# Second query tile's softmax in two halves of the keys, with a minimum as the causal mask in the last phase

## Chip, cores and metric

One Trainium2 chip, eight NeuronCores, one launch. Every core runs the same program on its own rows; no core sends anything to another. The metric is the device time of the slowest core, in microseconds (us).

## What is computed

One layer on 2048 rows of 256 values in f32: a feed-forward block on the normalized rows, added with a factor 0.5; causal attention with 16 heads of 16 values, added; the feed-forward block again. Cut to the attention:

```
Q, K, V = split_heads(x @ Wq.T), split_heads(x @ Wk.T), split_heads(x @ Wv.T)
scores = einsum('bhqd,bhkd->bhqk', Q, K) / sqrt(16)
scores = where(tril(ones((s, s))), scores, -inf)
out = einsum('bhqk,bhkd->bhqd', softmax(scores), V)
out = out.transpose(0, 2, 1, 3).reshape(b, s, 256) @ Wo.T

x = x + 0.5 * ffn(layernorm(x))
x = x + attn(layernorm(x))
x = x + 0.5 * ffn(layernorm(x))
```

## The kernel before

Core r owns the rows 8i + r, 256 of them, in two tiles of 128 queries. Every core computes the first feed-forward block, keys and values for all 2048 rows, in four chunks of 512, and then attention and the second feed-forward block for its own rows. The rows are ordered so that the first query tile needs only the first 1024 keys (eight tiles of 128) and the second one all sixteen tiles; for each query tile the last eight of its key tiles hold a diagonal: in the first of them the whole 128x128 square can be masked, in each of the others a band of 19 or 20 queries, the queries ahead of the band being dead and those behind it free.

All engines walk through one list, `ORDER`, written out by `make_order`, and each does its part of every event in that order. Attention is a list of 96 steps, `STEPS`, of (query tile, group of four heads, key tile): 4 x 8 for the first query tile, 4 x 16 for the second. A step has an event `s` (TensorE: scores of four heads into one PSUM bank, keys on the partitions; ScalarE: exponential into one of four probability buffers `pr`) and, three steps later, an event `pv` (TensorE: probabilities times values, with a column of ones that gives the sum, added up in bank 1). On a diagonal step TensorE first adds a mask by a product of an identity with `ahead`. After the last key tile of a group (`acc`) ScalarE copies the sums out, `accT` turns them on TensorE into bank 0 and VectorE divides (line 1045 and 1048); `attT` and `proj` turn and project a finished tile.

The maximum that a softmax subtracts is put into the scores as three more rows of the bf16 stack `Q`: TensorE computes scores with the queries on the partitions (`max0` for the first tile, line 1214, 512 keys at a time; `max1` for the second, line 1226, 1024 keys at a time in two banks), VectorE takes the maximum (line 1021 without a mask; line 916 with the mask added), and after the last piece of a group `top` (VectorE, line 1029) finds the largest, GpSimd splits it into three bf16 parts (lines 699 to 703), and `mturn` turns them on TensorE (line 1235) into bank 0 and VectorE copies them into `Q` (line 1033). The first score step of a group waits for that copy. For the second tile the list holds all sixteen pieces of the first 1024 keys, then those of the last 1024; the group's largest comes after its four pieces of the second half. They are fed one at a time between the score steps.

The score steps alternate between banks 6 and 7 until the maxima are through; from there on, two steps go out together on banks 4 to 7. ScalarE and VectorE work strictly in the order of the list. The maxima of the first tile are done during the last two chunks of the feed-forward block.

## Time and profile before

| | us |
|---|---|
| median of 3 runs | 289.69 (288.0 to 291.67) |
| the profiled execution | 288.55 |
| its span, first to last instruction of the slowest core | 286.0 |
| spans of the eight cores | 282.8 to 286.0 |
| TensorE busy | 259.5 (91%) |
| VectorE busy | 165.8 (58%) |
| ScalarE busy | 135.4 (47%) |

The profile page shows one execution on the slowest core. Busy shares are averages over stages that have different limits; TensorE's products are pipelined, so its busy share does not mean full use. PE is TensorE's matmul, PEld its weight load, DVE VectorE, ACT ScalarE, POOL GpSimd. PEclk is the clock granted to TensorE as a share of full speed.

### The profile page before, as it was taken

What the parts mean: (1) busy time and instruction counts of PE and PEld (TensorE: products, weight loads), DVE (VectorE), ACT (ScalarE), POOL (GpSimd) and SP (SyncE); (2) the same over time, 40 slices, a digit from 0 to 9 for tenths busy, and PEclk for the clock granted to TensorE, in tenths of its full rate; (3) what the DMA queues carried; (4) which work ended last, traced back from release to release, by engine and by line L of the source; (5) the groups of instructions that cost most, each with busy time, mean ns of one, the idle gap of its engine ahead of it and who ended that gap; (6) DMA issues with size and microseconds to landing.
All of it is one profiled execution on the core that took longest, in us unless ns stands there. A gap on an engine that the chain in (4) does not pass through costs nothing.

```text
span 286.0 us, 5746 instructions; the slowest of 8 cores (282.8 to 286.0 us)
## 1 busy us (share of the span) xinstructions
PE 259.5 (91%) x2232; PEld 196.3 (69%) x2232; DVE 165.8 (58%) x435; ACT 135.4 (47%) x292; POOL 35.0 (12%) x79
## 2 busy tenths in 40 slices
PE   7699999999999999999899959989879989889993
PEld 6588988788966788866788836644434556557782
DVE  1535888454775659786577871499995751000223
ACT  2377137862236723156521274533324457778521
POOL 4002200052000060001243101200020111000100
PEclk9799999999999999999999988999977999999999
DMA  6998020699902049200089104590000000000001
GB/s 77 324 243 275 3 59 17 162 206 191 149 3 73 0 112 174 46 2 2 11 196 180 30 11 101 160 172 3 2 0 3 2 0 5 2 2 3 0 0 37
DMA packets 15818, 21.73 MB, mean 76 GB/s; under 512 B 3056, under 2 KB 14064, under 8 KB 15408
## 3 DMA queue, kind: packets, MB, share of 16 engines
q1 hardware_dynamic: 15792, 21.38, 33.6%
q8 instruction: 17, 0.28, 0.4%
q14 instruction: 9, 0.07, 0.1%
HBM read 15.48 MB, written 3.80 MB: 67 GB/s over the span
## 4 chain that ended last, share of the span: by engine, by line
PE 74%; DVE 17%; DMA 3%; ACT 3%; issue 2%; SPq 0%; DVEq 0%; ACTq 0%
PE ps L1082 28%; PE ps L1156 22%; PE ps L1270 7%; DVE mxp L1021 6%; PE ps L1255 6%; DVE ps L916 4%; DMA raw_u<-in_up_w 3%; PE ps L1214 2%; PE ps L1226 2%; PE ps L1251 2%; PE ps L1115 2%; DVE xn L903 1%; PE ps L1074 1%; DVE Q L1033 1%; PE ps L1291 1%
## 5 line engine op out<-in xcount | busy, mean ns | idle before, releaser
L838 ACT ACTIVATE pr<-ps 128x512 f32<-128x512 f32 (+3 forms) x96 | 45.5, 494 | 36.1 <-PE ps L1255 33.6
L1156 PE MATMUL ps<-wd,hT 128*128 128x256 f32 x256 | 58.1, 380 | 0.0
L1082 PE MATMUL ps<-xT,wall 128*128 128x512 f32 x192 | 52.3, 419 | 0.6 <-DVE mxp L916 0.6
L1156 PEld LDWEIGHTS ps<-wd,hT 128*128 128x128 f32 x256 | 48.0, 190 | 6.2
L916 DVE CUSTOM_DVE_ANT_0 ps<-ps,mask 128x512 f32<-128x512 f32 (+1 forms) x48 | 41.3, 879 | 3.6 <-PE ps L1226 3.5
L1082 PEld LDWEIGHTS ps<-xT,wall 128*128 128x128 f32 x192 | 36.5, 192 | 8.5 <-DVE mxp L916 0.9
L1270 PE MATMUL ps<-pr,V 128*17 128x128 f32 (+6 forms) x768 | 32.5, 259 | 2.9 <-ACT sums L845 2.8
L1255 PE MATMUL ps<-Q,K 128*128 128x128 bf16 (+6 forms) x384 | 31.5, 212 | 1.2 <-DVE Q L1033 1.1
L1255 PEld LDWEIGHTS ps<-Q,K 128*128 128x128 bf16 x384 | 22.3, 101 | 9.6 <-issue 2.7
L799 ACT ACTIVATE sd<-mv,eps_z 128x1 f32<-128x1 f32 x18 | 5.3, 295 | 44.8 <-DVE mv L978 44.8
L769 ACT ACTIVATE relu<-ps 128x512 f32<-128x512 f32 x32 | 19.1, 597 | 13.2 <-PE ps L1082 13.0
L1082 PE MATMUL ps<-wall,xT 128*128 128x264 f32 (+1 forms) x132 | 24.8, 325 | 0.2 <-issue 0.2
L1226 PE MATMUL ps<-K,Q 128*128 128x512 bf16 x64 | 20.0, 398 | 3.6 <-DVE mxp L1021 2.1
L1082 PEld LDWEIGHTS ps<-wall,xT 128*128 128x128 f32 x132 | 19.6, 189 | 2.7 <-issue 0.4
L1270 PEld LDWEIGHTS ps<-pr,V 128*17 128x17 f32 x768 | 13.8, 97 | 9.9 <-ACT pr L838 3.7
L975 DVE TENSOR_TENSOR y<-ps,moe 128x256 f32<-128x256 f32 x18 | 7.6, 424 | 21.6 <-PE ps L1156 21.1
L1021 DVE TENSOR_REDUCE mxp<-ps 128x1 f32<-128x1024 f32 x16 | 18.4, 1216 | 3.1 <-PE ps L1226 3.1
L716 ACT ACTIVATE hT<-relu 128x512 f32<-128x512 f32 x32 | 19.6, 624 | 0.0
L1045 DVE RECIPROCAL inv<-ps 128x4 f32<-128x4 f32 x8 | 1.4, 180 | 29.6 <-PE ps L1277 29.6
L1082 PE MATMUL ps<-xT,wp 128*128 128x512 f32 (+1 forms) x72 | 15.4, 366 | 1.9 <-DVE Q L1033 1.1
L1082 PEld LDWEIGHTS ps<-xT,wp 128*128 128x128 f32 x72 | 11.6, 194 | 5.1 <-issue 2.1
L688 POOL TENSOR_TENSOR parts<-rest,parts 128x512 bf16<-128x512 f32 x8 | 9.1, 1160 | 48.3 <-ACT parts L811 48.3
(107 smaller groups left out, 317.4 us busy)
## 6 DMA issues: line engine op xcount, KB each, us to landing
k_parts_d<-parts SPq DMA_DIRECT2D x8, 384.0 KB, 4.0
K<-k_parts_d SPq DMA_DIRECT2D x4, 768.0 KB, 8.1
raw_x<-in_xT SPq DMA_DIRECT2D x8, 256.0 KB, 7.4
K<-ones SPq DMA_DIRECT2D x4, 512.0 KB, 6.1
K<-k_parts_d SPq DMA_DIRECT2D x4, 512.0 KB, 10.2
raw_u<-in_up_w SPq DMA_DIRECT2D x4, 256.0 KB, 7.8
wd<-in_down_w SPq DMA_DIRECT2D x1, 1024.0 KB, 10.3
x<-in_x SPq DMA_DIRECT2D x2, 512.0 KB, 6.9
```

The lines of the kernel that those rows point to most:

```text
L688: nc.gpsimd.tensor_tensor(parts[:, n % 2, 2], rest[:, n % 2], parts[:, n % 2, 1], ALU.subtract).then_inc(part_l, 1)
L716: nc.scalar.activation(hidden(c)[:, u % IC], relu[:, u % 2], ACT.Square).then_inc(hid_done, 1)
L769: nc.scalar.activation(relu[:, u % 2], ps[:, bank_of(event), :], ACT.Relu).then_inc(relu_done, 1)
L838: nc.scalar.activation(pr[:, e % NPR, :, q0:P], ps[:, bank_of(event), :].rearrange("p (j q) -> p j q", j=G)[:, :, q0:P], ACT.Exp, scale=SC ...
L916: return nc.vector.tensor_tensor_reduce(scores, scores, mask[:, first:first + w], 1.0, LOWEST, ALU.add, ALU.max, dst)
L975: nc.vector.tensor_tensor(y[:, k], ps[:, bank_of(event), 0:D], moe[:, k], ALU.add).then_inc(y_summed, 1)
L1021: last = nc.vector.tensor_reduce(mxp[:, 1, h, 0:1], scores, AX.X, ALU.max)
L1082: mm = nc.tensor.matmul(dst, lhs(a, k), rhs(b, k), start=(n == 0), stop=(n == 3 * len(chunks) - 1))
L1156: mm = nc.tensor.matmul(ps[:, bank_of(ring), 0:D], hid[:, i, P * j:P * j + P], wd[:, i, :], start=(i == 0), stop=(i == IC - 1))
L1226: mm = nc.tensor.matmul(ps[:, BANKS[event][c], :], Q[:, 1, h, :], K[2 * s + c][:, h, :], start=True, stop=True)
L1255: mm = nc.tensor.matmul(ps[:, bank_of(event), j * P + q0:j * P + P], K[kt // TC][:, h, P * (kt % TC):P * (kt % TC) + P], Q[:, t, h, q0:P], ...
L1270: mm = nc.tensor.matmul(ps[32 * j:32 * j + DH + 1, 1, P * g + q0:P * g + P], V[:, kt, G * g + j, :], pr[:, e % NPR, j, q0:P], start=(kt == ...
```

## The change

The second query tile is worked in two phases, so that attention has three phases of 32 steps: the first tile; the second tile with the first 1024 keys (nothing is masked there); the second tile with the last 1024 keys. Each phase has its own maximum, over its 1024 keys, and the `max1` pieces are 512 keys wide. In the list come first all pieces of the second phase, group by group, then all of the third, one piece to a score step. The second phase's sums are copied to `att_first`; a `factor` exp(scale x (phase's maximum - larger of the two)) is computed for both (three operations on VectorE, one on ScalarE), `scale_first` scales the second phase's sums, and the third phase's are scaled, added and divided. In the third phase the mask product on TensorE is gone: VectorE takes the minimum of the exponentials and `allowed` (0 or 3e38), on the whole square or on the band, and the value products wait for it. `allowed` is built by eight operations in the event `keep` in the second phase. The steps go out two at a time from the start, on banks 4 to 7; the lag is four steps, and there are six probability buffers. `max1` uses the banks 2 and 3. The diff, cut to its core (`first_query`, `last_query` and the release table change in form alone):

```diff
-NPR = 4
+NPR = 6
...
+PHASES = 3
+LATE = PHASES - 1
+RUN = 2
+LAG = 4
...
+def own_tile(f):
+    return min(f, OT - 1)
+def first_key(f):
+    return TILES if f == LATE else 0
+def diagonal(f):
+    return f != 1
...
+    def maxima(f):
+        steps, pieces, turns = [], 0, []
+        early = f == 0
+        for s, g, j, k in itertools.product(range(2 if early else 1), range(NG), range(G), range(1 if early else 2)):
+            steps.append(("max", G * g + j, s) if early else ("max", f, G * g + j, k))
+            pieces += 1
+            while turns and turns[0][0] <= pieces:
+                g1 = turns.pop(0)[1]
+                steps.append(("mturn", f, g1))
+                if f == LATE:
+                    steps.append(("scale_first", g1))
+            if s + k == 1 and j == G - 1:
+                steps.append(("top", f, g))
+                if f == LATE:
+                    steps.append(("factor", g))
+                turns.append((pieces + TURN_AFTER, g))
         for at, g in turns:
 
-            steps += [("pause", t)] * (at - pieces) + [("mturn", t, g)]
+            steps += [("pause", f)] * (at - pieces) + [("mturn", f, g)]
+            if f == LATE:
+                steps.append(("scale_first", g))
             pieces = at
...
+    early, late = maxima(0), maxima(1) + maxima(LATE)
...
+    steps = [(f, g, first_key(f) + n) for f in range(PHASES) for g in range(NG) for n in range(TILES)]
     done = 0
 
-    def score(n, run=1):
+    def score(n):
 
         nonlocal done
-        for i in range(n):
-            if i % run == 0:
-                for e in range(done, min(done + run, len(steps))):
+        for i in range(done, done + n):
+            if i % RUN == 0:
+                for e in range(i, min(i + RUN, len(steps))):
                     add(("s", e))
-            if done >= LAG:
-                add(("pv", done - LAG))
-                t, g, kt = steps[done - LAG]
-                if kt == CORES * (t + 1) - 1:
-                    add(("acc", t, g))
-                elif kt == 1 and NG * t + g:
-                    add(("accT", t - (g == 0), (g - 1) % NG))
-                elif (t, g, kt) == (1, 0, 3):
+            if i >= LAG:
+                add(("pv", i - LAG))
+                f, g, kt = steps[i - LAG]
+                at = kt - first_key(f)
+                if at == TILES - 1:
+                    add(("acc", f, g))
+                elif at == 1 and NG * f + g:
+                    add(("accT", f - (g == 0), (g - 1) % NG))
+                elif (f, g, at) == (1, 0, 3):
                     add(("attT", 0))
-                elif (t, g, kt) == (1, 0, 5):
+                elif (f, g, at) == (1, 0, 5):
                     add(("proj", 0))
-                elif (t, g, kt) == (1, 1, 3):
+                elif (f, g, at) == (1, 2, 3):
+                    add(("keep",))
+                elif (f, g, at) == (1, 1, 3):
                     add(("turn", "a", NC, 0))
                     statistics("a", NC)
-            done += 1
+        done += n
...
+    score(2)
     add(("turn", "b", end, 1))
-    score(3)
+    score(2)
     for w in range(KC):
         add(("k", end, w))
-        score(1)
+        score(2)
     add(("k2", end, 0))
-    score(1)
     add(("k2", end, 1))
     add(("stack", end))
     for j in range(TC):
         values(end, (j,))
         score(1)
-        if j % 2:
-            feed(late, 1, "max1")
-    left = NG * CORES - done
-    pieces = T1_AFTER - TC // 2
-    for n in range(pieces):
-        score((n + 1) * left // pieces - n * left // pieces)
         feed(late, 1, "max1")
     while late:
         score(1)
         feed(late, 1, "max1")
-        score(1)
-    paired = done
-    score(len(steps) - done + LAG, 2)
+    score(len(steps) - done + LAG)
...
+    rings = {"up": (2, 3), "k": (2, 3), "max0": (2, 3), "max1": (2, 3), "down": (4, 5), "v": (4, 5), "moe": (6, 7), "max0m": (6, 7)}
+    used = {2: 0, 4: 0, 6: 0, 8: 0}
...
+        elif e[0] == "s" or e[0] == "v" and e[1] >= NC - 2:
+            banks[e] = (4 + used[8] % 4,)
+            used[8] += 1
...
+                    if e == 4:
+                        act.wait_ge(x_done, NT)
...
+                elif kind == "factor":
+                    g = what[0]
+                    act.wait_ge(below_ready, 2 * (g + 1))
+                    nc.scalar.activation(factor[:, :, G * g:G * g + G], below[:, :, G * g:G * g + G], ACT.Exp,
+                                         scale=SCALE).then_inc(factor_ready, 1)
...
+                    f, h, k = what
+                    v_.wait_ge(max1_full, MAX1[event] + 1)
+                    scores = ps[:, bank_of(event), :]
+                    dst = mxp[:, f, h, k:k + 1]
+                    last = masked_max(scores, CH * k, CH, dst) if f == LATE else nc.vector.tensor_reduce(dst, scores, AX.X, ALU.max)
                     last.then_inc(max1_free, 1)
...
+                    if t == LATE:
+                        v_.wait_ge(qk_done, GROUP_END[LATE - 1, g])
...
+                elif kind == "s" and STEPS[what[0]][0] == LATE:
+                    e = what[0]
+                    f, g, kt = STEPS[e]
+                    n = kt - first_key(f)
+                    q0, q1 = first_query(n), last_query(n)
+                    v_.wait_ge(exp_done, e + 1)
+                    if e == GROUP_END[LATE - 1, NG - 1]:
+                        v_.wait_ge(allowed_ready, TILES)
+                    band = pr[:, e % NPR, :, q0:q1]
+                    keep = allowed[:, n, q0:q1].rearrange("p (a q) -> p a q", a=1)
+                    nc.vector.tensor_tensor(band, band, keep.broadcast_to([P, G, q1 - q0]), ALU.min).then_inc(masked, 1)
+                elif kind == "keep":
+                    for n in range(TILES):
+                        q0, q1 = first_query(n), last_query(n)
+                        nc.vector.tensor_scalar(allowed[:, n, q0:q1], ahead[:, n, q0:q1], 0.0, HIGHEST,
+                                                ALU.is_ge, ALU.mult).then_inc(allowed_ready, 1)
...
+                    f, g = what
+                    v_.wait_ge(acc_turned, NG * f + g + 1)
+                    heads = ps[:, 0, 0:P].rearrange("p (j r) -> p j r", j=G)[:, :, 0:DH + 1]
+                    group = slice(G * g, G * g + G)
+                    summed = heads
+                    if f == 1:
+                        nc.vector.tensor_copy(att_first[:, group], heads).then_inc(acc_read, 1)
+                        continue
+                    if f == LATE:
+                        summed = att_late[:]
+                        v_.wait_ge(first_scaled, g + 1)
+                        if g:
+                            v_.wait_ge(att_ready, g)
+                        nc.vector.tensor_tensor(summed, heads, spread(factor[:, 1, group], DH + 1), ALU.mult).then_inc(acc_read, 1)
+                        v_.wait_ge(acc_read, NG * f + g + 1)
+                        link(nc.vector.tensor_tensor(summed, summed, att_first[:, group], ALU.add))
+                        v_.wait_ge(att_turned, 1)
+                    link(nc.vector.reciprocal(inv[:], summed[:, :, DH]))
+                    nc.vector.tensor_tensor(att[:, DH * G * g:DH * G * (g + 1)].rearrange("p (j d) -> p j d", j=G), summed[:, :, 0:DH],
+                                            spread(inv[:], DH), ALU.mult).then_inc(att_ready if f == LATE else acc_read, 1)
+                elif kind == "factor":
+                    g = what[0]
+                    group = slice(G * g, G * g + G)
+                    v_.wait_ge(top_ready, NG * LATE + g + 1)
+                    link(nc.vector.tensor_tensor(m_both[:], mcol[:, 1, group], mcol[:, LATE, group], ALU.max))
+                    for k in range(2):
+                        nc.vector.tensor_tensor(below[:, k, group], mcol[:, 1 + k, group], m_both[:], ALU.subtract).then_inc(below_ready, 1)
+                elif kind == "scale_first":
+                    g = what[0]
+                    group = slice(G * g, G * g + G)
+                    v_.wait_ge(factor_ready, g + 1)
+                    v_.wait_ge(acc_read, NG + g + 1)
+                    nc.vector.tensor_tensor(att_first[:, group], att_first[:, group], spread(factor[:, 0, group], DH + 1),
+                                            ALU.mult).then_inc(first_scaled, 1)
...
+                    added = f == 0
+                    if added:
...
+                    if f == LATE:
+                        pe.wait_ge(masked, e - GROUP_END[LATE - 1, NG - 1] + 1)
+                    else:
+                        pe.wait_ge(exp_done, e + 1)
```

## Rows read from the trace of the kernel before

**Rows 1.** Spans and granted clock: the slowest core, and the first die's median.

```profile
core 5: 286.0 us, clock 0.976
...
die 0 (median of its cores): 284.1 us, clock 0.982
```

**Rows 2.** Stretch: length, busy us of PE, PEld, DVE, ACT, POOL; PEclk, DMA, GB/s.

```profile
184.50:211.50 27.00, 22.29 (x297) 11.26 (x296) 26.84 (x36) 8.24 (x21) 0.99 (x5) 0.99 0.35 60
211.50:236.00 24.50, 23.02 (x312) 12.49 (x312) 15.48 (x29) 12.30 (x25) 2.98 (x15) 0.87 0.01 2
236.00:262.40 26.40, 23.83 (x555) 16.49 (x553) 1.75 (x7) 20.54 (x47) 0.73 (x1) 1.00 0.01 3
```

**Rows 3.** Chain of waits, 184 to 224 us: start, length, what; x is the count.

```profile
184.47 11.39 DVE mxp L1021 x10
...
204.25 1.12 DVE ps L916
...
205.43 1.12 DVE ps L916
...
210.75 0.71 DVE Q L1033
...
221.18 0.43 PE ps L1226 x2
...
221.84 0.34 PE ps L1270 x8
...
223.07 1.06 PE ps L1291 x4
```

**Rows 4.** Timeline, VectorE, 88 us: masked maxima of 512; start, length, what.

```profile
88.82 0.73 DVE L916 CUSTOM_DVE_ANT_0 ps<-ps,mask 128x512 f32<-128x512 f32 x1
89.47 0.14 DVE L916 DVE_READ_ACCUMULATOR2_ANT mxp<- 128x1 f32 x1
89.47 0.73 DVE L916 CUSTOM_DVE_ANT_0 ps<-ps,mask 128x512 f32<-128x512 f32 x1
```

**Rows 5.** Timeline, VectorE, 206 us: from a group's largest to the next piece.

```profile
206.65 0.16 DVE L1029 TENSOR_REDUCE mcol<-mxp 128x4 f32<-128x8 f32 x1
...
207.07 1.22 DVE L916 CUSTOM_DVE_ANT_0 ps<-ps,mask 128x1024 f32<-128x1024 f32 x1
```

**Rows 6.** Timeline, TensorE: step 48, and one group's pairs of steps from 246 us.

```profile
230.33 0.40 PE L1255 MATMUL ps<-Q,K 128*128 128x128 bf16 x4
...
246.48 0.62 PE L1255 MATMUL ps<-Q,K 128*128 128x128 bf16 x8
247.03 0.63 PE L1270 MATMUL ps<-pr,V 128*17 128x128 f32 x16
247.59 0.39 PE L1251 MATMUL ps<-ahead,ident 128*128 128x512 bf16 x1
...
248.40 0.63 PE L1270 MATMUL ps<-pr,V 128*17 128x128 f32 x16
248.96 0.21 PE L1251 MATMUL ps<-ahead,ident 128*128 128x76 bf16 x1
...
249.50 0.63 PE L1270 MATMUL ps<-pr,V 128*17 128x128 f32 x16
```

**Rows 7.** Timeline, TensorE, 244 us: the first product after a group's sums.

```profile
244.64 0.41 PE L1270 MATMUL ps<-pr,V 128*17 128x128 f32 x8 [1.22 <-ACT sums L845]
```

**Rows 8.** Groups by line and shape: count | busy us, mean ns | idle before.

```profile
L1270 PE MATMUL ps<-pr,V 128*17 128x128 f32 x384 | 19.2, 288 | 2.8 <-ACT sums L845 2.8
...
L1270 PE MATMUL ps<-pr,V 128*17 128x20 f32 x64 | 1.9, 189 | 0.1
...
L960 DVE TENSOR_SCALAR ahead<-queries,need 128x19 bf16<-128x19 f32 x3 | 1.0, 385 | 0.0
```

**Rows 9.** Busy time, one stretch: core 0 first, core 5 second; columns as in rows 2.

```profile
211.50:218.30 6.80, 6.16 (x96) 3.41 (x95) 6.05 (x12) 4.26 (x8) 1.00 (x5) 1.00 0.01 4
...
211.50:218.30 6.80, 6.80 (x67) 3.35 (x67) 4.16 (x8) 3.15 (x6) 0.99 (x5) 0.53 0.00 1
```

159 lines of the change are left out of this document (65 added, 94 removed).

## The prediction

> **What bounds the kernel now.** I read four views. First the spans by core: the profiled core took 286.0 us, the median core of the other die 284.1 [rows 1]. The 1.9 us between them has one cause that can be seen: in the stretch from 211.5 to 218.3 us this core's TensorE was granted 0.53 of full speed, its 1.2 GHz level, and core 0 in the same stretch 1.00, the 2.4 GHz level [rows 9]. Then the busy time by stretch. The reader is to see three stages of the attention that have three different limits [rows 2]. From 184.5 to 211.5 VectorE is busy 26.84 of 27.0 us; from 211.5 to 236 it has 15.48 of 24.5 and TensorE works 23.0; from 236 to 262.4 VectorE has 1.75, and TensorE and ScalarE share the work. The chain of waits says the same: ten unmasked maxima in a row, 11.39 us, carry it from 184.47, then the masked ones [rows 3]. The cause is in the order: the first score step of the second tile needs the maximum over all 2048 keys of its four heads, so most of the sixteen unmasked maxima (1024 wide) and the first group's masked ones stand before it. Only 18 of the 96 steps (14 to 31) run as cover meanwhile. After 236 VectorE has nothing left to do.
>
> So 24.7 us of VectorE time are idle after 236 and 9.0 between 211.5 and 236, while 27 us are bound by it. Spreading the maxima is what could be won. The question is what the spreading costs.
>
> **Part by part.** The anchor is 184.5 us, where the value products of the last chunk are over. Before, steps 0 to 12 have been issued there; after it, by the new order, 0 to 13: two tiles' scores go out together and only one 512-wide maximum per step stands between, so one score step more (0.27, half of the pair from 246.48 to 247.03 [rows 6]) stands against four maximum products fewer. I take the same time.
>
> *Maxima.* 32 of 1024 keys become 64 of 512. Masked ones start 1.18 apart at 1024 [rows 3] and 0.65 apart at 512 [rows 4]: 0.53 a half, 0.12 fixed. An unmasked one at 1024 takes 11.39/10 = 1.14, so at 512 it is 1.14 - 0.53 = 0.61. VectorE pays 16 x (2 x 0.61 - 1.14) + 16 x (2 x 0.65 - 1.18) = 1.3 + 1.9 = 3.2 us. The Trainium skill (VectorE: DVE Perf Modes, The TRN2 errata) says that every instruction pays a fixed latency of its own, against many small tiles, and gives (N + 151)/0.96 ns. By it the 32 extra instructions would cost 5.0 us, an estimate from that page, not 3.2, and the time 289.8, not 288.0; the rows show part of the fixed latency overlapped.
>
> *Added on VectorE.* The largest of four heads, the larger of the two maxima and the two differences to it: four small operations a group. In the rows the small reduction, the reciprocal and the product between 206.65 and 207.07 take 0.42 together, 0.14 each [rows 5]. Four turned maxima more: 0.71 each [rows 3]. Reading and scaling the first half's sums: 0.15 each; joining the halves: two operations, 0.3. The 32 minima: the first of a group covers 512 elements, 0.07 fixed (1.14 less two halves of 0.53) plus 0.53 = 0.6; the seven others 80, by the same terms 0.15 to 0.20, taken 0.16; together 1.7 a group. Building the mask to take the minimum with: eight operations, between 0.14 [rows 5] and 0.385 [rows 8] each, 1.1 to 3.1; I take 2.0, near the middle, because their inputs are long there.
>
> *Removed on TensorE.* The 32 mask products of the last phase. Between the start of a pair's scores and of what follows lie 0.81 and 0.54 for the first two masked pairs of a group, 0.55 for a full pair without mask [rows 6]; so the wide mask product costs about 0.25 and, as an estimate from the second pair, which has fewer columns, a narrow one 0.05: 0.6 a group, 2.4 in all.
>
> *New waits.* The probabilities' products wait for the minimum, not the exponential; the minimum stands in VectorE's queue ahead of later maxima, which wait behind it for ScalarE. ScalarE waits for the factor's differences with the next exponentials behind it; the four steps of lag cover that wait (four steps are 4 us there). GpSimd splits four maxima more, used eight steps later. Two further waits on ScalarE (exponential 4, and the gate's scaling at the end) guard memory that the two added probability buffers share; what they wait for is over long before. No DMA is added or moved; SyncE's events keep their order. The four extra sums read by ScalarE are barriers: before, the first product after one waited 1.22 us [rows 7]. Now two tiles' scores go out ahead of it and ScalarE goes on, so I take 0.3.
>
> *The sum by groups of eight steps.* TensorE for a masked group: scores 0.81 + 0.54 [rows 6] + 0.42 + 0.36 (the last two pairs shrunk likewise, an estimate) = 2.1; value products 0.34 each at full width [rows 3] down to about 0.24 (99 ns less at 20 columns [rows 8]), 2.3; eight maxima at half of 0.43 [rows 3], 1.8; two transposes 0.5: 6.7. VectorE has less, 8 x 0.61 + 1.3. But each turned maximum is followed one step later by the transpose of the sums into the same bank 0, which waits until VectorE has ended its piece (0.61) and copied (0.71), with only one value product (0.34) between: about 1.0 of stall. Hence 7.7.
> - steps 14, 15: 1.3; 16 to 31: 15.4;
> - 32 to 39, unmasked, scores 4 x 0.55, with an attention transpose: 8.3; 40 to 47, with the output projection (1.06 [rows 3]) and five maxima: 9.1. That is 218.6 us at step 48.
> - 48 to 55: now VectorE sets the pace. Eight masked maxima 5.2, their read-outs 0.3, largest and factor 0.6, turn 0.71, sums and scaling 0.3, mask building 2.0: 9.1.
> - 56 to 63: VectorE 7.1, TensorE 7.3 and 0.6 of stall: 7.9.
> - 64 to 71: VectorE 7.1 + 1.7 of minima + 0.5 of waits for exponentials: 9.3.
> - 72 to 79: five maxima, minima, factor, join: 7.0.
> - 80 to 95, no maxima: scores 1.5, values in pairs 2.1, barrier 0.3, twice 3.9: 7.8; the last exponential, minimum and product: 1.0.
>
> 184.5 + 34.1 + 42.1 = 260.7 us, against 262.4 before. With the unchanged tail of 286.0 - 262.4 = 23.6 the span is 284.3, 1.7 less. The profiled execution took 288.55, 2.55 more than its span, and the median of the runs is 1.14 above that: 284.3 + 2.55 + 1.14 = 288.0 us.
>
> So VectorE's work after 184.5 grows from 44.1 us [rows 2] to some 64 (more by: halving 3.2, turned maxima 2.9, largest 0.6, factors 1.8, reading and scaling 1.2, joining 1.2, minima 6.8, mask 2.0), and most of the 11.7 us won by step 48 (the 49th step was at 230.3 [rows 6], now 218.6) is given back between 48 and 79.
>
> **The rivals.**
> *Faster: the order hides VectorE.* The stalls at bank 0 vanish because the maxima run two pieces ahead, mask building costs 1.1, and the exponentials are always there. Then groups 16 to 47 save 3.8, 48 to 79 save 0.9 + 0.8 + 0.5: end at 254.7, time 282.0, 2.7% faster. For it: two banks of maxima are a buffer of 1.2 us, as long as one stall. Against it: the copy and the transpose share one bank whatever runs ahead.
>
> *Slower: VectorE's small instructions cost their whole duration.* If nothing overlaps, a masked piece is 0.73 + 0.14 [rows 4], less 0.03 between them: 0.84, not 0.65. 32 x 0.19 = 6.1; minima, factors and mask building the same way about 3: end at 269.8, time 297.1, 2.6% slower. It decides when other operations stand between the pieces, since only neighbours of the same kind overlapped in rows 4; after step 64 two minima stand between every two pieces. This is also what the rule of the Trainium skill on the fixed latency (same page and section) would make of it.
>
> *The clock.* Core 5 was at 1.2 GHz from 211.5 [rows 9], after TensorE had stood still for the turned maximum of 210.75 [rows 3]; at half speed 7 us of its work cost up to 3.5. Between 48 and 79 TensorE has 5 to 7 us of work in 9, in small pieces with pauses. A fall there gives 291.5, no change by the measure. The Trainium skill (TensorE: Matmul & The Clock Gate, A second HAM failure mode) tells of short pauses at cycling PSUM banks that make the clock go back and forth; the trace has one such fall on one core of the two compared.
>
> *It does not do what it says:* the second tile's steps start no earlier, because pieces of maxima stay ahead of them in TensorE's order. Then step 48 stays at 230.3 us and the end comes 10 us later than before. The order puts the first turned maximum twelve steps ahead of its use, so I give it little.
>
> **How the numbers follow.** Forecast (gain nearly given back, within 2%) 0.40; clock fall (within 2%) 0.12; faster rival 0.26; slower rival 0.19; no earlier start 0.03. A measurement of this kernel can tell about 2% from no change. Faster by more than that: 0.26; within: 0.52; slower: 0.22. The likeliest is 288.0, its own range 284 to 292. The range for 8 in 10 reaches to the faster rival's 282 and to 296, just short of the slower one's 297.1, since both hold more than one in ten.
>
> **What the new profile would show.** Step right: step 48's first exponential near 218 us; VectorE busy over 90% from there to about 250; unmasked maxima 0.61 apart where VectorE has no other work; waits of TensorE for VectorE's copy of the turned maximum before each transpose of the sums. Wrong: VectorE idle there (faster), masked pieces over 0.75 apart (slower), granted clock under 0.9 between 220 and 255. The sum is wrong as a whole if the end of the attention lies outside 255 to 269.

## The result and the profile after

| | before | after |
|---|---|---|
| median | 289.84 us (20 runs) | 292.48 us (20 runs) |
| ratio after to before | | 1.0089, 95% interval 1.0063 to 1.0115 |
| the profiled execution | 288.55 | 290.09 |
| its span on the slowest core | 286.0 (core 5) | 288.3 (core 6) |
| span, mean of the eight cores | 284.25 | 286.5 |
| VectorE busy | 165.8 | 186.6 |

Slower by 0.9%, where the forecast was 288.0 us, 0.6% faster; 292.48 still lies between the forecast's 282 and 296. The medians are of all runs, the ratio leaves out those that stand over 1.5% above their kernel's fastest or had one die at a lower clock. The profiled execution of the change was the fastest of its 20. Spans and mean granted clock of the cores, after:

```profile
core 0: 284.9 us, clock 0.976
core 1: 288.0 us, clock 0.962
...
core 6: 288.3 us, clock 0.973
...
die 0 (median of its cores): 285.9 us, clock 0.973
```

It is not one unlucky core: die 0's median went from 284.1 [rows 1] to 285.9. Busy time by the same stretches as [rows 2], with the same columns, on core 6:

```profile
184.50:211.50 27.00, 22.46 (x364) 12.84 (x366) 20.28 (x39) 11.52 (x29) 2.99 (x15) 0.94 0.36 61
211.50:236.00 24.50, 22.46 (x322) 12.53 (x319) 18.74 (x61) 13.68 (x30) 2.17 (x11) 1.00 0.01 2
236.00:262.40 26.40, 21.48 (x400) 12.91 (x403) 23.18 (x87) 13.53 (x39) 3.69 (x16) 0.94 0.01 2
```

VectorE's 26.84, 15.48 and 1.75 us became 20.28, 18.74 and 23.18, together 62.2 where the prediction had some 64. The work was spread, and the stretch in which VectorE had been idle is now the one that it fills. The granted clock (the number before the DMA share) is 0.94 in the first and the last stretch: two falls.

The exponentials on ScalarE give the pace of the 96 steps. Timeline of ScalarE after, core 0 (start, length, what): the exponentials that begin with steps 16, 48, 64 and 80, and the last pair, 94 and 95; then, on the slowest core (6), those of steps 16 and 48:

```profile
185.12 1.08 ACT L860 ACTIVATE pr<-ps 128x512 f32<-128x512 f32 x2 [1.38 <-PE ps L1333]
...
219.12 2.21 ACT L860 ACTIVATE pr<-ps 128x512 f32<-128x512 f32 x4
...
234.47 1.08 ACT L860 ACTIVATE pr<-ps 128x512 f32<-128x512 f32 x2 [0.71 <-PE ps L1333]
...
252.01 1.09 ACT L860 ACTIVATE pr<-ps 128x512 f32<-128x512 f32 x2 [1.74 <-PE ps L1333]
...
259.82 0.43 ACT L860 ACTIVATE pr<-ps 128x152 f32<-128x152 f32 x2 [0.59 <-PE ps L1333]
```

```profile
186.46 1.08 ACT L860 ACTIVATE pr<-ps 128x512 f32<-128x512 f32 x2 [1.38 <-PE ps L1333]
...
222.78 2.21 ACT L860 ACTIVATE pr<-ps 128x512 f32<-128x512 f32 x4
```

The same steps 16 and 48 before, on core 0 and on core 5:

```profile
188.87 0.60 ACT L838 ACTIVATE pr<-ps 128x512 f32<-128x512 f32 x1 [1.21 <-PE ps L1255]
...
228.09 1.68 ACT L838 ACTIVATE pr<-ps 128x512 f32<-128x512 f32 x3 [0.35 <-PE ps L1255]
```

```profile
189.08 0.60 ACT L838 ACTIVATE pr<-ps 128x512 f32<-128x512 f32 x1 [1.21 <-PE ps L1255]
...
230.76 1.68 ACT L838 ACTIVATE pr<-ps 128x512 f32<-128x512 f32 x3 [0.34 <-PE ps L1255]
```

Read in this way for every core and kernel they give the account on which the rest stands. An interval is the time between the starts of two exponentials (step 95 of the new order is taken as the middle of the last pair; where a row of the timeline merges several steps, the start of the instruction itself is taken). Cores without a fall of the clock or a stop of TensorE (both shown below) in an interval agree within about 0.05 us, so one number stands for them. The last column is the time from the first exponential of all to the end of the span, mean of the eight cores.

| us | 16 to 48 | 48 to 64 | 64 to 80 | 80 to 95 | first exponential to end |
|---|---|---|---|---|---|
| before, seven cores | 39.22 | 11.46 | 10.00 | 9.62 | 117.03 |
| before, core 5 (early fall) | 41.68 | 11.46 | 10.00 | 9.63 | |
| after, typical core (late fall) | 33.99 | 15.35 | 17.45 | 8.01 | 119.32 |
| after, core 6 (both falls) | 36.32 | 15.35 | 17.03 | 8.24 | |
| mask on TensorE (halves alone) | 34.00 | 15.16 | 15.18 | 7.84 | 115.80 |
| minimum alone | 38.75 | 12.41 | 9.57 | 9.21 | 116.67 |
| no mask in the last phase | 33.99 | 14.94 | 14.70 | 7.52 | 114.41 |
| scores of 64 to 79 twice | 34.00 | 15.57 | 16.96 | 7.52 | 118.21 |
| minima twice | 33.99 | 15.35 | 22.18 | 9.08 | 127.11 |
| halves, keys held, later turns | 31.76 | 15.16 | 15.18 | 7.84 | 113.97 |

On a typical core the change gains 5.2 us between steps 16 and 48 and loses 3.9 and 7.45 in the next two intervals; the last gives 1.6 back. The table leaves out two ends: from the first exponential to step 16 the change gains 3.1 us (19.1 for 22.2, mean of the cores), and behind step 95 it loses 0.7 (24.9 for 24.2). With the falls on single cores that makes the loss of 2.3 in the last column.

Two stretches with a lower clock. First the late one: TensorE's waits on core 0 and, by four microseconds, its busy time and granted clock (columns of the second fence: stretch, length, PE busy, granted clock, DMA share, GB/s):

```profile
237.22 0.39 PE L1302 MATMUL ps<-K,Q 96*128 96x512 bf16 x1 [0.53 <-DVE mxp L946]
241.79 0.39 PE L1302 MATMUL ps<-K,Q 96*128 96x512 bf16 x1 [0.69 <-DVE mxp L946]
245.88 0.39 PE L1302 MATMUL ps<-K,Q 96*128 96x512 bf16 x1 [1.16 <-DVE mxp L946]
```

```profile
240.00:244.00 4.00, 3.31 (x56) 1.00 0.01 2
244.00:248.00 4.00, 2.75 (x44) 0.89 0.02 4
248.00:252.00 4.00, 3.40 (x45) 0.50 0.00 0
252.00:256.00 4.00, 3.73 (x92) 0.75 0.02 4
```

The products of the maxima wait longer and longer for a bank that VectorE has not read yet; then the granted clock is 0.50, the 1.2 GHz level. All eight cores of this execution have such a fall in the last groups; before, none had one between 220 and the end of the attention. (A further fall, between 165 and 177 us, is on every core of both kernels, with a granted clock of 0.72 or 0.86 over that stretch. The change does not touch it, and it is left out here.) The early fall is on core 6 alone. Its TensorE timeline and clock around 200 us:

```profile
199.68 0.30 PE L1359 MATMUL ps<-ident,sums 128*128 128x128 f32 x1 [1.00 <-DVE Q L1067]
200.03 0.20 PE L1329 MATMUL ps<-ahead,ident 128*128 128x80 bf16 x1
200.06 0.18 PE L1333 MATMUL ps<-Q,K 128*128 128x38 bf16 x1
201.09 0.23 PE L1333 MATMUL ps<-Q,K 128*128 128x38 bf16 x3 [0.84 <-issue]
```

```profile
200.00:202.00 2.00, 1.13 (x19) 0.81 0.00 0
202.00:204.00 2.00, 2.00 (x17) 0.50 0.03 8
```

The wait of 1.00 for VectorE's copy is the forecast stall, found on every core. The 0.84 behind it was not foreseen: it lies between the first and the second of a step's four products, where no wait stands in the program ("issue" means that the profile shows nothing that was waited for).

### The profile page after: what moved, and what is told of

It is laid out like the page before. It is cut to its first block, busy times and chain, and to the rows that moved or that the text cites. A ratio compares the mean times of both kernels' runs of the same rounds, so it can differ in the third digit from the quotient of the medians.

```text
span 288.3 us, 5892 instructions; the slowest of 8 cores (284.9 to 288.3 us)
## 1 busy us (share of the span) xinstructions
PE 257.6 (89%) x2204; PEld 196.3 (68%) x2220; DVE 186.6 (65%) x559; ACT 133.6 (46%) x300; POOL 39.2 (14%) x99
## 3 DMA queue, kind: packets, MB, share of 16 engines
HBM read 15.48 MB, written 3.80 MB: 67 GB/s over the span
## 4 chain that ended last, share of the span: by engine, by line
PE 71%; DVE 17%; issue 4%; DMA 3%; ACT 3%; POOL 1%; SPq 0%; DVEq 0%; POOLq 0%; ACTq 0%
PE ps L1160 29%; PE ps L1234 22%; DVE ps L946 5%; PE ps L1352 5%; PE ps L1333 4%; PE ps L1302 3%; DMA raw_u<-in_up_w 3%; DVE Q L1067 2%; PE ps L1193 2%; DVE xn L930 1%; PE ps L1292 1%; PE ps L1152 1%; DVE pr L1080 1%; DVE mxp L1052 1%; ACT pr L860 1%
## 5 line engine op out<-in xcount | busy, mean ns | idle before, releaser
L860 ACT ACTIVATE pr<-ps 128x512 f32<-128x512 f32 (+3 forms) x96 | 42.0, 494 | 29.0 <-PE ps L1333 28.9
L946 DVE CUSTOM_DVE_ANT_0 ps<-ps,mask 128x512 f32<-128x512 f32 x64 | 43.4, 704 | 1.5 <-PE ps L1302 1.3
L1352 PE MATMUL ps<-pr,V 128*17 128x128 f32 (+6 forms) x768 | 33.9, 262 | 1.2 <-DVE pr L1080 0.9
L1333 PE MATMUL ps<-Q,K 128*128 128x128 bf16 (+6 forms) x384 | 26.9, 211 | 1.1 <-issue 1.0
L1052 DVE TENSOR_REDUCE mxp<-ps 128x1 f32<-128x512 f32 x32 | 21.3, 688 | 8.7 <-PE ps L1302 6.9
L785 ACT ACTIVATE relu<-ps 128x512 f32<-128x512 f32 x32 | 19.1, 597 | 13.5 <-PE ps L1160 13.3
L1302 PE MATMUL ps<-K,Q 96*128 96x512 bf16 (+1 forms) x55 | 21.8, 397 | 3.3 <-DVE mxp L946 3.2
L1352 PEld LDWEIGHTS ps<-pr,V 128*17 128x17 f32 x768 | 14.4, 98 | 11.9 <-ACT pr L860 3.9
L715 POOL TENSOR_SCALAR mneg<-mcol 128x4 f32<-128x4 f32 x12 | 2.7, 222 | 108.7 <-DVE mcol L1060 108.7
```

The lines of the kernel that those rows point to most:

```text
L785: nc.scalar.activation(relu[:, u % 2], ps[:, bank_of(event), :], ACT.Relu).then_inc(relu_done, 1)
L860: nc.scalar.activation(pr[:, e % NPR, :, q0:P], ps[:, bank_of(event), :].rearrange("p (j q) -> p j q", j=G)[:, :, q0:P], ACT.Exp, scale=SC ...
L946: return nc.vector.tensor_tensor_reduce(scores, scores, mask[:, first:first + w], 1.0, LOWEST, ALU.add, ALU.max, dst)
L1052: last = masked_max(scores, CH * k, CH, dst) if f == LATE else nc.vector.tensor_reduce(dst, scores, AX.X, ALU.max)
L1302: nc.tensor.matmul(ps[:, bank_of(event), :], Q[0:r, 1, h, :], K[2 * (f - 1) + k][0:r, h, :], start=True, stop=True).then_inc(max1_full, 1)
L1333: mm = nc.tensor.matmul(ps[:, bank_of(event), j * P + q0:j * P + P], K[kt // TC][:, h, P * (kt % TC):P * (kt % TC) + P], Q[:, own_tile(f), ...
```

## The experiments

The theory after the result: the path by steps was forecast nearly right as a sum; what was wrong is the clock, twice. VectorE's pace lets TensorE pause until its clock falls late in the attention, and the forecast compared a core without an early fall with one that had it. The rivals: the minima or the halves cost more by themselves than was reckoned; or the stalls at bank 0 are no part of the path.

**1. The mask back on TensorE** (the halves alone).

```diff
-                    added = f == 0
+                    added = diagonal(f)
...
-                    if f == LATE:
-                        pe.wait_ge(masked, e - GROUP_END[LATE - 1, NG - 1] + 1)
-                    else:
-                        pe.wait_ge(exp_done, e + 1)
+                    pe.wait_ge(exp_done, e + 1)
```

> The halves alone: in the last phase the causal mask is again added to the scores by TensorE, there is no minimum and no mask to take it with. Theory A (VectorE paces steps 48 to 79, and its pauses let TensorE fall to 1.2 GHz late in the attention): VectorE loses 8.8 us of work, TensorE gets 2.4 us back. Steps 48 to 63 then go by TensorE, 7.7 us for eight instead of 8.3; 64 to 79 take 8.0 and 7.5 instead of 8.4 and 8.9; the last sixteen 9.0 instead of 9.85; the granted clock stays at 1.00 from 240 to 262 on most cores. End of the attention 257, five us earlier than with the change; ratio to the kernel before 0.987 (0.978 to 0.995). Rival B (the halves themselves are what costs, by their extra turned maxima and sums): the end stays at 260 to 262 and the ratio at 1.00 to 1.01.

Measured 0.9924 (0.9881 to 0.9968): theory A, at the upper end of what it allowed. Steps 48 to 64 took 15.16 us for 15.35, 64 to 80 took 15.18 for 17.45. No core fell between 220 and the end of the attention; core 0 from 246 to 256, where the changed kernel had 0.66:

```profile
246.00:256.00 10.00, 8.41 (x193) 1.00 0.01 4
```

So the halves alone are a gain of 0.8%, and the minima turn it into a loss.

**2. The minimum alone**, on the kernel before, for the last eight key tiles of each group of the second tile; mask building and the minimum itself as in the change.

```diff
-                    if diagonal(e):
+                    added = diagonal(e) and not by_min(e)
+                    if added:
...
-                    pe.wait_ge(exp_done, e + 1)
+                    if by_min(e):
+                        pe.wait_ge(masked, TILES * g + kt - CORES + 1)
+                    else:
+                        pe.wait_ge(exp_done, e + 1)
```

> The kernel before with the minimum alone: one maximum over all keys, and for the eight masked key tiles of each group of the second tile VectorE takes the minimum on the exponentials instead of TensorE adding the mask. In that stretch VectorE has 1.75 us of work in 26.4. Theory A (a minimum costs only where VectorE is already the bound): TensorE's products go from 23.8 to 21.4 us in the stretch, the minimum stands as one more link between exponential and product, 0.2 to 0.6 us, which three steps of lag cover in part; building the mask costs VectorE up to 2 us at a place where it is busy. Ratio to before 0.990 to 1.000. Rival B (the extra link between ScalarE and TensorE is the cost, wherever it stands): TensorE waits for the minimum in each group, over 0.5 us eight times; ratio 1.005 to 1.02.

Measured 0.9984 (0.9948 to 1.0020), inside what A expected, but not told apart from no change; the table says why. Where VectorE is idle the minimum gains: 0.43 us in 64 to 80 and 0.41 in 80 to 95; it gains 0.47 before 48. In 48 to 64, where VectorE still had the last maxima, it loses 0.95, and behind step 95 another 0.3 (24.5 to the end for 24.2). TensorE's waits there, core 1, for the minimum (line 1054):

```profile
231.15 0.24 PE L1299 MATMUL ps<-pr,V 128*17 128x20 f32 x8 [0.59 <-DVE pr L1054]
...
239.57 0.41 PE L1299 MATMUL ps<-pr,V 128*17 128x128 f32 x8 [0.96 <-DVE pr L1054]
```

**3. TensorE kept busy** in the change, where it waits for VectorE.

```diff
-                    for j in range(G):
+                    for j in list(range(G)) * (2 if 64 <= e < 80 else 1):
```

> The change with the score products of steps 64 to 79 done twice, the second over the first, which adds about 3 us of TensorE work in a stretch where TensorE waits for VectorE some 3 us in 16. Theory A (those pauses are what ends in the fall to 1.2 GHz, and the fall costs 1 to 3 us): the granted clock stays at 1.00 from 240 to 262 on most of the cores, the end comes at 260 to 262 on the typical core although there is more work, and the ratio to before is 0.998 to 1.008, at or under that of the change (1.009). Rival B (the fall is not due to the pauses, or costs nothing): the fall stays, or goes without any gain; the added products delay the maxima by 1 to 3 us; ratio 1.012 to 1.02.

Measured 1.0014 (0.9984 to 1.0045). More work and less time: on seven of eight cores the clock no longer falls, and 64 to 95 takes 24.48 us instead of 25.46. The stretch from 246 to 256 on core 0, and on core 5, the one that still fell:

```profile
core 0: us, PE busy (x), PEclk, DMA share, GB/s
246.00:256.00 10.00, 7.73 (x185) 1.00 0.01 2
...
core 5: us, PE busy (x), PEclk, DMA share, GB/s
246.00:256.00 10.00, 8.34 (x169) 0.85 0.01 2
```

The pauses bring the fall, and the fall costs time; rival B is out. The interval is clear of the change's (1.0063 to 1.0115). The 2.2 us between the two are more than the 1.0 of a typical core; on core 1 of the changed kernel, with the longest fall, 64 to 95 took 26.55 us.

**4. Turned maxima later**, so that copy and transpose are no neighbours in bank 0.

```diff
-                turns.append((pieces + TURN_AFTER, g))
+                turns.append((pieces + (TURN_AFTER if early or g == NG - 1 else 6), g))
```

> The change with the second tile's turned maxima put three pieces later in the order (all but each phase's last group), so that VectorE's copy of the turned maxima out of bank 0 and TensorE's transpose of the sums into it are no neighbours any more. Theory A (the 1.0 us stall before that transpose is a true part of steps 16 to 47, where TensorE sets the pace): steps 16 to 31 take 7.0 us for eight instead of 7.85, in all 2.5 to 4 us earlier at step 48; after it VectorE sets the pace and gives part of it back. End 2 to 3.5 us earlier than with the change, ratio to before 0.997 to 1.003. Rival B (VectorE is the bound from 184 on, and TensorE only waits at another place): the stall moves to the products of the maxima, the end is the same within 0.7 us, ratio 1.006 to 1.012.

Measured 1.0085 (1.0053 to 1.0117): by its time, rival B. The trace speaks against reading it so. The stall is gone and steps 16 to 24 take 6.98 us instead of 7.85. But all eight cores now stop at one place, one step after that of core 6 above, for 0.5 to 2.6 us, again inside a step; on core 1:

```profile
197.95 0.17 PE L1333 MATMUL ps<-Q,K 128*128 128x20 bf16 x1
200.00 0.24 PE L1333 MATMUL ps<-Q,K 128*128 128x20 bf16 x3 [1.88 <-issue]
```

With that, falls of the clock behind it and 18.0 to 19.0 us for steps 64 to 80 (17.45 in the change) the gain is lost. The run doesn't decide what it was made for; it raised the question of the ninth.

**5. Halves alone with the later turns** (edits 1 and 4).

> The halves alone (mask on TensorE, as in the first experiment) and the second tile's turned maxima three pieces later as in the fourth. Theory A (without the minima TensorE sets the pace all the way, so what the later turn takes off steps 16 to 64 is kept): steps 16 to 48 take 32.7 us on an undisturbed core instead of 34.0, 48 to 64 14.7 instead of 15.16, 64 to 80 15.2 or less, 80 to 95 7.84; 1.7 to 2.2 us under the halves alone, ratio to before 0.986 (0.981 to 0.991). Rival B (the later turn leaves VectorE or GpSimd late for steps 64 on, or brings falls of the clock on more cores): 64 to 80 takes over 16, or more than three cores fall below 0.9; ratio 0.992 to 1.000.

Measured 1.0041 (1.0005 to 1.0076), rival B and worse than it: the same stop on seven cores. Core 0 stood 2.98 us, its clock fell, and it took 37.4 us for steps 16 to 48; core 1, which did not stop, took 31.88. Steps 64 to 80 took 16.44 instead of 15.18 even on undisturbed cores, so the last phase's turns must stay early.

**6. The copies on ScalarE** (edits 1 and 4, and for the second tile's `mturn` in place of VectorE's copy:)

```diff
+                elif kind == "mturn" and what[0]:
+                    t, g = what
+                    act.wait_ge(top_turned, MTURN[event] + 1)
...
+                    nc.scalar.copy(Q[PARTS:SCORE, own_tile(t), G * g:G * g + G, :],
+                                   ps[PARTS:SCORE, 0, :].rearrange("p (j q) -> p j q", j=G)).then_inc(mrow_ready, 1)
```

> As the run before (halves, mask on TensorE, later turns), and the second tile's eight turned maxima are copied out of bank 0 by ScalarE instead of VectorE, which loses 8 x 0.71 us. Theory A (VectorE is not the bound any more once the minima are gone): at most 0.7 us earlier than the run before, ratio 0.983 to 0.990. Rival B (ScalarE's queue is in order: a copy that waits for the turn holds the exponentials behind it): TensorE waits for exponentials behind each copy, 0.2 to 0.4 us eight times; ratio 0.990 to 1.000. Rival C (VectorE still paces steps 48 to 80 in the halves alone): 48 to 80 falls from 30.3 to under 28.5 us, ratio under 0.982.

Measured 0.9996 (0.9967 to 1.0024): the number is rival B's, the mechanism again the stop (seven cores, up to 3.41 us). Undisturbed intervals were shorter than in the fifth (48 to 64 14.63 for 14.96, 64 to 80 15.94 for 16.44), 0.8 us of what A allowed 0.7. As a test of VectorE's share it is inconclusive.

**7. Every minimum twice.**

```diff
+                    link(nc.vector.tensor_tensor(band, band, keep.broadcast_to([P, G, q1 - q0]), ALU.min))
                     nc.vector.tensor_tensor(band, band, keep.broadcast_to([P, G, q1 - q0]), ALU.min).then_inc(masked, 1)
```

> The change with every minimum of the last phase taken twice, one after the other, which adds some 1.7 us of VectorE work to each group of eight steps. Theory A (VectorE paces steps 64 to 79, a minimum's whole duration counts there): steps 64 to 80 take 20.9 us or a little more instead of 17.45, with some 0.2 to 0.5 more in 80 to 95 and after the last step; ratio 1.020 to 1.028. Rival B (the minimum costs as a link between exponential and product, not by VectorE's time): each step's products come 0.15 to 0.6 later but four steps of lag hide it; 64 to 80 grows by less than 1.2; ratio 1.009 to 1.014.

Measured 1.0335 (1.0280 to 1.0391), A's direction, beyond its size: 64 to 80 grew by 4.7 us, not 3.4. More waiting meant more of the lower clock (core 0):

```profile
240.00:244.00 4.00, 4.00 (x45) 0.55 0.00 0
...
256.00:260.00 4.00, 3.04 (x52) 0.50 0.00 0
```

**8. No mask in the last phase at all** (no minimum; the products wait for the exponential; `added` stays `f == 0`).

```diff
-                    if f == LATE:
-                        pe.wait_ge(masked, e - GROUP_END[LATE - 1, NG - 1] + 1)
-                    else:
-                        pe.wait_ge(exp_done, e + 1)
+                    pe.wait_ge(exp_done, e + 1)
```

> The change without any causal mask on the exponentials of the last phase: neither the minimum nor the product that adds the mask, nor the mask to take the minimum with (this part of the computation is left out). It gives the floor that both ways of masking stand on. Theory A (the minimum is dearer than the mask product, since VectorE paces here and TensorE has room): steps 64 to 80 take 14.3 to 14.9 us against 15.18 with the mask on TensorE and 17.45 with the minima, 80 to 95 7.2 against 7.84 and 8.01; no fall of the clock after 240; ratio 0.985 to 0.990. Rival B (VectorE's maxima and copies pace steps 64 to 79 also without minima): 64 to 80 stays at 15.2 or above, the masks on TensorE are hidden, ratio 0.990 to 0.995.

Measured 0.9899 (0.9858 to 0.9939), A's numbers: 64 to 80 in 14.70, 80 to 95 in 7.52 (A had 7.2), no fall between 220 and the end of the attention. Above this floor, from the first exponential to the end as a mean of the cores and with what falls they have, the mask on TensorE costs 1.4 us (115.80 less 114.41), the minima 4.9 (119.32 less 114.41); 0.6 of these lie behind step 95, where the last value products wait for the last minima (24.9 us to the end for 24.3).

**9. The last keys' transfers held back.** In the change, the three transfers of the last chunk's stacked keys ran from 186 to 201 us on core 6 and are needed at step 46.

```diff
                     sp.wait_ge(parts_stored, 16 * KC * (c + 1))
+                    if c == NC - 1:
+                        sp.wait_ge(qk_done, NG * TILES)
```

> The change, with the last chunk's stacked keys (three transfers, 14 us to land, needed from step 46 on) held back on SyncE until the 32nd step's scores are done. Question: on core 6 of the changed kernel TensorE stood still 0.84 us at 201.09 between two products of one step, with no wait between them, then fell to 1.2 GHz and lost 2.3 us over steps 16 to 47; core 1 had 0.21 at the same products, six cores none. Theory A (the instructions behind that place come late while those transfers are under way): no such pause over 0.3 us before 212 on any core, no fall between 198 and 212, steps 16 to 48 take 34.0 us on all eight; the slowest core gains up to 2, ratio 1.000 to 1.006, while the fall after 240 stays. Rival B (the pause belongs to the place in the stream, or the fall comes from the 1.0 us wait at the sums alone): one or two cores still take over 36 us for steps 16 to 48, ratio 1.007 to 1.012. Risk: the keys come late for step 46's maximum, which would show as a wait for them near 215.

Measured 1.0044 (1.0003 to 1.0086), where A expected it; the interval overlaps that of the change, so the time alone decides nothing. In the trace no core stopped, none fell between 180 and 240, all eight took 33.98 to 34.00 us for steps 16 to 48. The place where core 6 had stopped, here on core 0, is one group of four products again:

```profile
201.14 0.20 PE L1331 MATMUL ps<-ahead,ident 128*128 128x80 bf16 x1
201.18 0.26 PE L1335 MATMUL ps<-Q,K 128*128 128x38 bf16 x4
```

By chance it also prices the late fall: core 4 had the same waits (0.69 and 1.16) and kept its clock, the other seven did not. From 240 on, core 4:

```profile
244.00:248.00 4.00, 2.84 (x55) 1.00 0.01 2
248.00:252.00 4.00, 2.73 (x60) 1.00 0.01 4
252.00:256.00 4.00, 2.92 (x77) 1.00 0.00 0
```

It took 17.04 and 7.53 for the last two intervals, where the five cores whose fall ran its full course took 17.44 and 8.01 to 8.03: the late fall costs 0.9 us.

**10. Halves alone, keys held** (edits 1 and 9).

> The halves alone (mask on TensorE) with the same transfers held back. Theory A: the halves alone had two cores with the pause (0.57 and 0.84 us) and one with a fall, 36.25 us for steps 16 to 48 against 34.0; without them the slowest core comes up to 2 us earlier, ratio 0.985 to 0.990 against 0.9924. Rival B (the pause has another cause): ratio 0.990 to 0.996, a core with over 36 us remains.

Measured 0.9918 (0.9888 to 0.9949), the time rival B named: not told apart from the first experiment's 0.9924. In the trace it went by A (no stop, no early fall, 33.98 to 34.01 us on all cores). What the stop and one fall on one core of eight cost was too little for these seven runs to show.

**11. The same, with the second phase's turned maxima later.**

```diff
-                turns.append((pieces + TURN_AFTER, g))
+                turns.append((pieces + (6 if f == 1 and g < NG - 1 else TURN_AFTER), g))
```

> As the run before, and the turned maxima of the second phase alone three pieces later (the last phase's stay, since moving them made steps 64 to 79 take 16.4 us for 15.2). Theory A (the 1.0 us stalls are on the path, and what the later turns lost in the fourth and fifth experiments was the same pause, met earlier by a faster TensorE): steps 16 to 48 take 31.8 to 32.2 us on all cores, 64 to 80 15.2, no pause over 0.3; ratio 0.978 to 0.985, the fastest of all. Rival B (a TensorE that runs ahead meets the next late thing): over 33 us for steps 16 to 48 on half of the cores, ratio 0.988 to 1.000.

Measured 0.9828 (0.9754 to 0.9902), 284.38 us: the fastest, ahead of both kernels, inside A's range. Steps 16 to 48 take 31.76 us on all eight cores, 2.2 less. So the 1.0 us stalls at bank 0 were on the path, and what ate the gain in the fourth to sixth runs was the stop, together with the last phase's later turns (64 to 80 in 15.18 us here, 16.44 in the fifth). The 113.97 of the table holds two cores that were granted 0.81 from 256 us to the end and lost 2.9 us there; the other six have 113.2.

**12. TensorE kept busy in the kernel before**, ahead of step 32.

```diff
+                    if (t, g, kt) == (1, 0, 0):
+                        bank_free(event)
+                        for j in 4 * list(range(G)):
+                            nc.tensor.matmul(ps[:, bank_of(event), j * P:j * P + P], K[0][0:PARTS, j, 0:P], Q[0:PARTS, 1, j, :],
+                                             start=True, stop=True)
                     if kt == 0:
                         pe.wait_ge(mrow_ready, NG * t + g + 1)
```

> The kernel before, with sixteen small products into a bank about to be overwritten while TensorE waits 1.15 us for the copy of the turned maxima ahead of step 32. Question: how much of the time before is the early fall that only core 5 of the profiled execution had (41.68 us for steps 16 to 48 against 39.22 on the seven others), which the forecast counted as saved. Theory A (that wait brings the fall): no core falls between 208 and 220, all eight take 39.2 to 39.5 us, the slowest core comes 1 to 2 us earlier; ratio 0.993 to 0.998. Rival B (the fall comes without regard to this wait): a core with over 41 us remains, ratio 0.999 to 1.003.

Measured 0.9939 (0.9905 to 0.9973). The wait ahead of step 32 before, on core 5:

```profile
211.50 0.61 PE L1255 MATMUL ps<-Q,K 128*128 128x128 bf16 x4 [1.15 <-DVE Q L1033]
```

It is filled now, 0.25 us of it are left (core 0):

```profile
211.64 1.06 PE L1243 MATMUL ps<-Q,K 96*128 96x128 bf16 x16
212.95 0.40 PE L1260 MATMUL ps<-Q,K 128*128 128x128 bf16 x4 [0.25 <-DVE Q L1033]
```

No core falls between 180 us and the end of the attention, all eight take 39.21 or 39.22 us for steps 16 to 48. That alone could be chance, with one fall on eight cores before. But the steps take no less time than on a core without a fall, and yet the runs are faster: theory A. Sixteen useless products make the kernel before 0.6% faster, so the early fall is a part of its time. Over all compared runs a core's span is 0.33 us shorter in the mean (284.36 for 284.69); a fall of 2.45 us on every eighth core would be 0.31. Why it comes on one core and not on another, with the same wait, stays open.

## Why the forecast went wrong, and where it was right

The prediction put the end of the attention at 260.7 us on the slowest core; the next products start at 264.60 on core 6, so the span came out at 288.3 instead of 284.3. The 3.9 us are three terms:

- **The early fall, 2.33 us** (36.32 less 33.99, 0.84 of it the stop that it follows). The step that failed is "184.5 + 34.1 + 42.1 = 260.7 us, against 262.4 before". The 262.4 are core 5's, whose fall of [rows 9] cost it 2.45 us (41.68 less 39.22); the sum beside them has no fall in it. The text had named this fall in its first paragraph and then counted it as saved. Like against like, on core 5, the sum says 260.7 against 262.4 - 2.45 = 259.95, a loss of 0.75 us: the right sign. For the time of the slowest core the fall is worth less than 2.45: without it core 3 would have been the slowest of that execution, at 285.4, and the twelfth run, which shows that the fall is not peculiar to one execution, puts it at 0.6%, some 1.8 us. In the changed kernel an early fall came back from another cause, the stop of the ninth run.
- **The late fall, 0.70 us on core 6** (17.03 + 8.24 less 17.04 + 7.53), 0.9 on a typical core, 2.0 on core 1. The sum has no term for it. The rival "The clock" was the right mechanism in nearly the right place (from about step 76 on; named for 48 to 79), with a chance of 0.12 and a price of up to 3.5. It stood as an alternative to the forecast, but it came on top of it, on every core of the profiled execution. The Trainium skill (TensorE: Matmul & The Clock Gate, A second HAM failure mode) describes short pauses at cycling PSUM banks that send the clock back and forth; the trace agrees as to the pauses, with the waits of 0.53, 0.69 and 1.16 us ahead of the fall, and the third run shows that they bring it; back and forth it does not go here, each core falls once and comes back once in these groups. Why core 4 of the ninth run kept its clock with the same waits stays open.
- **The sum by groups, 0.9 us.** That it is so near is in part luck: 1.65 us too much for steps 48 to 63 stand against 2.6 too little elsewhere. Term by term:

| steps | forecast | core 6, without falls | why |
|---|---|---|---|
| 16 on | scores at 185.8 | 185.82 | the first exponential follows at 186.46, from which the intervals count: 0.66 |
| 16 to 47 | 32.8 | 33.99 | two waits of steps 40 to 47 left out: 0.41 for GpSimd's split and 0.66 for a copy |
| 48 to 63 | 17.0 | 15.35 | mask building took 0.69 us, not 2.0; the other 0.3 stay open |
| 64 to 79 | 16.3 | 17.04 | the last group's maximum is late for step 80: a wait of 1.65 for GpSimd's split (run 9, core 4) |
| 80 to the end | 8.8 | 7.53 + 1.20 | right |

Of the median's 4.5 us the other 0.6 are the tail (0.1: before, the next products started at 262.30, not 262.4) and the way from the span to the median, 4.2 us here (1.8 to the time of the profiled execution, 2.4 from there), where 2.55 + 1.14 had been taken.

Most prices of the prediction held. VectorE on core 0 of the changed kernel, last phase and mask building:

```profile
225.64 0.78 DVE L1085 TENSOR_SCALAR allowed<-ahead 128x128 f32<-128x128 bf16 x8
226.33 0.69 DVE L946 CUSTOM_DVE_ANT_0 ps<-ps,mask 128x512 f32<-128x512 f32 x1
...
235.54 0.83 DVE L1080 TENSOR_TENSOR pr<-pr,allowed 128x512 f32<-128x512 f32 x2
236.40 0.70 DVE L946 CUSTOM_DVE_ANT_0 ps<-ps,mask 128x512 f32<-128x512 f32 x1
...
237.02 0.73 DVE L946 CUSTOM_DVE_ANT_0 ps<-ps,mask 128x512 f32<-128x512 f32 x1
...
237.67 0.38 DVE L1080 TENSOR_TENSOR pr<-pr,allowed 128x76 f32<-128x76 f32 x2
237.97 0.69 DVE L946 CUSTOM_DVE_ANT_0 ps<-ps,mask 128x512 f32<-128x512 f32 x1
```

A group's minima start-to-start: 0.86 for the pair with the wide one, 0.30 for the first narrow pair and 0.31 for the others (the pair at 239.22 in the same view), together 1.78 us; 1.7 was forecast. Two masked pieces with no minimum between start 0.62 apart (236.40 to 237.02), no more than the 0.65 of [rows 4]; with two narrow minima between it is 0.95 (237.02 to 237.97), of which 0.30 are the minima's. So the rival "Slower" is refuted: what stands between neighbours overlaps too. The Trainium skill (VectorE: DVE Perf Modes, The TRN2 errata), whose (N + 151)/0.96 (the page has it for f32 tensor_tensor, which the minima are and the maxima are not) would have made the forecast 289.8, gives the wide minimum's duration well (691 ns by it, 689 in the groups by shape), but not the pace: two narrow minima would take 0.47 by it and took 0.30. "Faster" failed on its own condition: VectorE did not get out of the way. The forecast stall of 1.0 before each transpose of the sums was found at 1.00 and, by run 11, was worth 2.2 us over steps 16 to 48.

What the minima really cost is that they stand in a stretch that VectorE in large part already paced: their 3.56 us over the two groups of steps 64 to 79 lengthen these by 2.34 against no mask at all (17.04 without a fall, less 14.70). Against the mask on TensorE it is 2.3 us (17.45 less 15.18, 0.4 of it the fall) and 0.57 more behind step 95 (24.93 less 24.36 to the end of the span), where the prediction had credited TensorE with 2.4 us in all that it could not use there.

## What to carry to other kernels

Before a sum is set against a measured end, take out of that end whatever the sum doesn't contain: an incident of the clock on the slowest core is not a saving unless the change removes what brings it. Work moved from an engine with room to the engine that sets the pace costs most of its length there (2.34 of 3.56 us here), and where the slack appears on TensorE its clock can be the second price; a few useless products in that slack can be cheaper than the pause. When an engine is made to run ahead, look for what it meets next: here a stop that cost more than the stall removed.

## What was not expected of the hardware

TensorE can stand still inside a step, between two products with no wait between them, at one place of its stream (the same products on all cores of a kernel that stop), for 0.2 to 3.4 us: two cores of eight in the changed kernel, two or three in the first, third, seventh and eighth run, eight in the fourth, seven in the fifth and in the sixth, where it came there earlier. On core 0 of the fifth run, whose three transfers, issued from 189.12 on, took up to 14.1 us:

```profile
201.21 0.17 PE L1331 MATMUL ps<-Q,K 128*128 128x20 bf16 x1
204.36 0.26 PE L1331 MATMUL ps<-Q,K 128*128 128x20 bf16 x3 [2.98 <-issue]
```

With these transfers issued after step 31 it was gone on all 24 cores of runs 9 to 11. That the transfers bring it is shown. What TensorE lacks meanwhile can be read from the packets of the DMA queues. The page of the changed kernel counts 18 packets of a queue that it calls instruction (q8), of 16 KB each. One of them came on core 0 of the fifth run between 201.4 and 203.1 us (packets, MB, share of the 16 DMA engines):

```profile
q8 instruction: 1, 0.02, 5.4%
```

It landed at 203.00, and TensorE went on 1.36 us later. So it is on all 33 cores that stopped, in the eight kernels whose transfers were not held: however long TensorE stood, it went on 1.20 to 1.56 us after such a packet had landed. On the cores of these kernels that did not stop, the packet had landed 1.26 to 3.98 us before TensorE reached the place; in runs 9 to 11, 5.8 to 8.1 us. And with the keys in flight it landed 12.2 to 16.0 us after the one before it, with the keys held 7.3 to 10.2. So TensorE waits, by these times, for a packet of instructions that the keys delay; the profile names no releaser, and what the packet holds is not in it. The Trainium skill (Runtime: NRT & Kernel Launch, Instruction fetch mechanics) says that an engine's sequencer fetches its next block of instructions over a DMA queue of its own and that the crossing is mostly hidden; the packets fit the first, and here the crossing was not hidden.
